# Reordered issue lists on five engines, and two PSUM banks swapped, in a cross-attention layer

## The chip, the cores and the metric

The kernel runs on one core of a Trainium2 chip. A core has TensorE (matrix products), VectorE, ScalarE and GpSimdE, and SyncE, whose queue issues all DMAs here. The metric is the device time of one execution in microseconds (us).

## What is computed

One encoder layer with cross attention, 128 sequences of 128 tokens of 256 features, 16 heads of 16, all float32:

```python
q = heads(query @ Wq + bq); k = heads(key @ Wk + bk); v = heads(values @ Wv + bv)
scores = where(j < i, q @ k.T / 4, -1e30)
attn = softmax(scores); attn[:, :, 0, :] = 0
x = layer_norm(query + attn @ v @ Wo + bo) * ln1_g + ln1_b
out = layer_norm(x + relu(x @ W1 + b1) @ W2 + b2) * ln2_g + ln2_b
```

## The kernel before

The work is cut into 64 groups of two sequences (256 tokens). It is a software pipeline over groups, with no loop on the chip: each engine has its own list of steps, a function `iteration(it)` that is written out for `it` from -3 to 68 and skips groups that don't exist. In one iteration the steps of several groups stand side by side: attention of group `it` (eight units of four heads: `scores`, `maxima`, `exponentials`, `reciprocals`, `normalise`, `probs_transpose`), projections of group `it + 1`, transposes of the inputs of group `it + 2`, `attend` and `out_project` of group `it - 1`, and the feed-forward part of group `it - 2`. The engines run their lists independently, and semaphores alone hold them together; `it` is only a label. An engine takes its instructions in the order of its list, so a step that waits holds all behind it.

Dense products are split: each operand is kept as a high part and a low rest (`xT`, `cT`, `zT`, `qT`, `kT`, `aT`, `hT`, all fp32r), and three products (`SPLIT`, line 29) stand for one. So a PSUM result is read twice: ScalarE writes the high part (`x_hi`, `c_hi`, `z_hi`, line 541; `q_hi`, `k_hi`, 562; `h_hi`, 584; `att_hi`, 593), and then VectorE the rest (`x_lo`, `c_lo`, `z_lo`, 678; `q_lo`, `k_lo`, 700; `att_lo`, 748). For the hidden layer VectorE writes the full value (`h_full`, 740) and GpSimdE subtracts (`h_lo`, 890).

The three PSUM banks of `ps_dense` are shared by twelve results; `BANK` says which bank holds which, and `HELD_BY` which result (and how many groups back) must have been taken before the bank may be written (`bank_free`, 306). `ps_scores` and `ps_probsT` have two banks each: unit m takes bank m % 2, `probs` has four buffers.

After attention, `norm1_sum` (782) adds the residual, `norm1_stats` (756) and `norm1_moments` (762, 764) give mean and variance, GpSimdE's `rstd1` (905) the reciprocal root, and `norm1` standardises `u1` in place with two instructions, one for each sequence (770): this is z1. TensorE's `z_transpose` (323) waits for both, and GpSimdE's `scale_z1` (911) and `offset_z1` (918) make the residual of the second half. The second norm has the same chain: `norm2_sum` (803), `norm2_stats`, `norm2_moments`, `rstd2` (924), `norm2` (770 too), `scale_z2` (930), `offset_z2` (935), `store` (268).

k goes to the stacked form that `scores` (445) reads by way of DRAM: `spill_k` (244) writes the high and the low part, `stack_k` (255) reads them back, four DMAs for part 0 and two for part 1, and `stack_q` (234) copies q within SBUF, six DMAs for each half. `scores` of unit 0 waits for the whole k stack. All of these, the loads of x, c and the residual's x, and `store` are issued by SyncE in the order of its list.

The new lists keep all functions and change only their order and their group offsets, and two entries of `BANK` with the matching `HELD_BY`.

Of the kernel before, what the change touches and what calls it, by code (L numbers as in the profile page):

```python
# [29 lines left out]

ITERATIONS = range(-3, NG + 5)

BANK = {"xT": 1, "zT": 0, "v": 2, "q": 1, "cT": 0, "f1_0": 0, "k": 0, "f1_1": 1, "f1_2": 2, "f1_3": 0,
        "wo": 1, "f2": 2}

HELD_BY = {"q": ("xT", 0), "f1_1": ("q", -3), "wo": ("f1_1", 1), "xT": ("wo", 3), "zT": ("cT", -3),
        "f1_0": ("zT", 0), "k": ("f1_0", 3), "f1_3": ("k", -3), "cT": ("f1_3", 4), "v": ("f2", 3),
        "f1_2": ("v", -2), "f2": ("f1_2", 0)}
TAKES = {"q": KC, "k": KC}

# [12 lines left out]
def encoder_layer(nc, x, ctx_in, Wq, bq, Wk, bk, Wv, bv, Wo, bo, ln1_g, ln1_b, W1, b1, W2, b2, ln2_g, ln2_b, out):  # L53
    ctx = ExitStack()
    with ctx:
# [153 lines left out]
        def _(sp):  # L209
# [10 lines left out]
            def next_x(g):  # L220
                if g > 0:
                    load_x(g)

            def next_c(g):
                if g > 0:
                    load_c(g)

            def stack_q(g, i):
                if exists(g):
                    sp.wait_ge(taken["q"], KC * (g + 1))  # L230
                    need(sp, s_scores, (g - 1) * UNITS)
                    for s, half in enumerate(QPART):
                        for j in (2 * i, 2 * i + 1):
                            sp.dma_start(f32(q_stack[g % 2][32 * s:32 * s + 32, j]),  # L234
                                         f32(qT[32 * j:32 * j + 32, half])).then_inc(s_qstack[i], 16)

            def spill_k(g, part):
                if exists(g):
                    if part == 0:
                        sp.wait_ge(s_hi["k"], KC * (g + 1))  # L240
                    else:
                        sp.wait_ge(taken["k"], KC * (g + 1))
                    need(sp, s_kstack, 16 * 2 * PARTS * (g - 1))
                    sp.dma_start(k_dram[g % 2, part].rearrange("c p t -> p c t"), f32(kT[:, part])).then_inc(s_kspill[part], 16)

            def stack_k(g, part):
                if exists(g):
                    sp.wait_ge(s_kspill[part], 16 * (g + 1))
                    need(sp, s_scores, (g - 1) * UNITS)
                    if g == 0:  # L250
                        sp.wait_ge(s_kzero, 2)
                    for s, half in enumerate(KPART):
                        if half == part:
                            for e in range(2):
                                sp.dma_start(f32(k_stack[g % 2][32 * s + DK * e:32 * s + DK * (e + 1), :, e, :]),  # L255
                                             k_rows[g % 2, part, e]).then_inc(s_kstack, 16)
                    if g == 0 and part == 1:
                        load_weight(5)

            def load_residual(g):  # L260
                if exists(g):
                    need(sp, taken["wo"], g)
                    sp.dma_start(x_res[:], x_v[g]).then_inc(s_xres, 16)

            def store(g):
                if exists(g):
                    sp.wait_ge(s_o, g + 1)
                    sp.dma_start(out_v[g], o_tok[:]).then_inc(s_out, 16)
# [4 lines left out]
                    sp.dma_start(raw, dram_v[:, c:c + n, :]).then_inc(s_w[i], 16)  # L273

            def iteration(it):
                store(it - 4)
                load_residual(it)
                stack_k(it + 1, 1)
                stack_q(it + 1, 1)
                stack_q(it + 2, 0)  # L280
                spill_k(it + 2, 0)
                next_c(it + 3)
                spill_k(it + 2, 1)
                next_x(it + 3)
                stack_k(it + 2, 0)

            load_weight(0)
            load_x(0)
# [14 lines left out]
        def _(pe):  # L303
# [73 lines left out]
            def z_transpose(g):  # L377
                if exists(g):
                    pe.wait_ge(s_z1, GB * (g + 1))
                    transposes(g, "zT", u1)  # L380
# [95 lines left out]
            def iteration(it):  # L476
                scores(it, 0)
                z_transpose(it - 2)
                probs_transpose(it - 1, 5)
                q_project(it + 1)  # L480
                scores(it, 1)
                probs_transpose(it - 1, 6)
                ff_up(it - 2, 0)
                scores(it, 2)
                v_project(it)
                ff_up(it - 2, 1)
                probs_transpose(it - 1, 7)
                scores(it, 3)
                k_project(it + 1)
                ff_up(it - 2, 2)  # L490
                probs_transpose(it, 0)
                scores(it, 4)
                attend(it - 1)
                probs_transpose(it, 1)
                ff_up(it - 2, 3)
                scores(it, 5)
                out_project(it - 1)
                probs_transpose(it, 2)
                ff_down(it - 2, 0)
                scores(it, 6)  # L500
                c_transpose(it + 2)
                ff_down(it - 2, 1)
                probs_transpose(it, 3)
                scores(it, 7)
                x_transpose(it + 2)
                ff_down(it - 2, 2)
                probs_transpose(it, 4)
                ff_down(it - 2, 3)

            for it in ITERATIONS:  # L510
                iteration(it)
# [3 lines left out]
        def _(act):  # L515
# [78 lines left out]
                      .then_inc(s_hi["att"], 1)  # L594

            def iteration(it):
                take_probsT(it - 1, 6)
                h_hi(it - 2, 1)
                exponentials(it, 2)
                take_probsT(it - 1, 7)  # L600
                k_hi(it + 1)
                exponentials(it, 3)
                att_hi(it - 1)
                h_hi(it - 2, 2)
                take_probsT(it, 0)
                h_hi(it - 2, 3)
                exponentials(it, 4)
                take_probsT(it, 1)
                exponentials(it, 5)
                c_hi(it + 2)  # L610
                take_probsT(it, 2)
                exponentials(it, 6)
                x_hi(it + 2)
                take_probsT(it, 3)
                exponentials(it, 7)
                z_hi(it - 1)
                take_probsT(it, 4)
                exponentials(it + 1, 0)
                q_hi(it + 2)
                take_probsT(it, 5)  # L620
                h_hi(it - 1, 0)
                exponentials(it + 1, 1)

            for it in ITERATIONS:
                iteration(it)
# [3 lines left out]
        def _(dve):  # L629
# [187 lines left out]
                    standardise(1, u2, g, s_rs2, s_z2)  # L817

            def iteration(it):
                reciprocals(it - 1, 7)  # L820
                z_lo(it - 2)
                norm2_sum(it - 3)
                maxima(it, 1)
                norm2_stats(it - 3)
                q_lo(it + 1)
                reciprocals(it, 0)
                maxima(it, 2)
                h_full(it - 2, 0)
                norm2_moments(it - 3)
                take_v(it)  # L830
                reciprocals(it, 1)
                maxima(it, 3)
                h_full(it - 2, 1)
                norm2(it - 3)
                reciprocals(it, 2)
                k_lo(it + 1)
                maxima(it, 4)
                reciprocals(it, 3)
                att_lo(it - 1)
                h_full(it - 2, 2)  # L840
                maxima(it, 5)
                h_full(it - 2, 3)
                norm1_sum(it - 1)
                reciprocals(it, 4)
                norm1_stats(it - 1)
                maxima(it, 6)
                norm1_moments(it - 1)
                reciprocals(it, 5)
                c_lo(it + 2)
                maxima(it, 7)  # L850
                norm1(it - 1)
                reciprocals(it, 6)
                x_lo(it + 2)
                maxima(it + 1, 0)

            for it in ITERATIONS:
                iteration(it)
# [3 lines left out]
        def _(pool):  # L861
# [73 lines left out]
                    nc.gpsimd.tensor_tensor(o_tok[:], o_tok[:], row(be2_row), ALU.add).then_inc(s_o, 1)  # L935

            def iteration(it):
                normalise(it - 1, 2)
                normalise(it - 1, 3)
                h_lo(it - 3, 2)  # L940
                h_lo(it - 3, 3)
                normalise(it - 1, 4)
                rstd1(it - 2)
                offset_z1(it - 3)
                normalise(it - 1, 5)
                scale_z2(it - 4)
                normalise(it - 1, 6)
                offset_z2(it - 4)
                scale_z1(it - 2)
                normalise(it - 1, 7)  # L950
                residual(it - 1)
                normalise(it, 0)
                rstd2(it - 3)
                h_lo(it - 2, 0)
                normalise(it, 1)
                h_lo(it - 2, 1)

            for it in ITERATIONS:
                iteration(it)
# [27 lines left out]
```

## Time and profile before

| | us |
|---|---|
| median of 3 runs (lowest to highest) | 1736.67 (1733.97 to 1752.82) |
| profiled execution | 1736.67 |
| its span, first to last instruction | 1734.9 |
| TensorE matmul busy | 1678.8 (97%) |
| VectorE busy | 1548.2 (89%) |
| ScalarE busy | 1421.8 (82%) |
| GpSimdE busy | 1352.7 (78%) |

The span is what the trace covers; the device time has 1.8 us more around it. Busy time counts an instruction from its start to its end, and neighbours on an engine overlap by some hundredths, so a step's length is best read from start to start. Matmuls are pipelined: a product lasts about 0.28 us, and the next starts 0.12 us after it.

### The profile page before, as it was taken

To read this page: it belongs to the slowest core of one execution; us is meant where nothing else is said; L and a number is where in the kernel's file an instruction comes from. 1 tells how busy PE (TensorE), PEld (TensorE's weight loads), DVE (VectorE), ACT (ScalarE), POOL (GpSimd) and SP (SyncE) were. 2 spreads that over 40 slices of the span, in tenths; PEclk is the share of its full clock that TensorE was granted. 3 is DMA by queue.
4 is the path that set the end of the run, shared out by engine and by line. 5 is a ranking of instruction groups with operands and counts; after the bars stand their busy time and mean duration, and the time that the engine had idled before them with its cause. 6 is when DMAs were issued, how large, how long until landed. Compare 5 with 4: busy or idle time off the path is not lost.

```text
span 1734.9 us, 54149 instructions
## 1 busy us (share of the span) xinstructions
PE 1678.8 (97%) x17184; PEld 1650.1 (95%) x17184; DVE 1548.2 (89%) x6744; ACT 1421.8 (82%) x5633; POOL 1352.7 (78%) x1230
## 2 busy tenths in 40 slices
PE   5699999999999999999999999999999999999996
PEld 4599999999999999999999999999999999999996
DVE  5689999999999999999999999999999989989985
ACT  2788888888888888888888888888888888888882
POOL 2468788788778778888878788788878878878886
PEclk7899999999999999999999999999999999999998
DMA  6645644654654554564564564564564564564530
GB/s 173 131 110 107 140 120 110 138 128 105 136 136 101 132 138 100 131 142 101 126 144 101 125 144 102 123 143 105 122 143 104 122 142 109 116 140 104 126 75 25
DMA packets 202619, 209.09 MB, mean 121 GB/s; under 512 B 26976, under 2 KB 177504, under 8 KB 202336
## 3 DMA queue, kind: packets, MB, share of 16 engines
q1 hardware_dynamic: 202336, 205.63, 51.8%
q8 instruction: 140, 2.29, 0.6%
q14 instruction: 143, 1.17, 0.3%
HBM read 104.87 MB, written 50.33 MB: 89 GB/s over the span
## 4 chain that ended last, share of the span: by engine, by line
PE 94%; DMA 2%; DVE 1%; issue 1%; SPq 1%; POOL 1%; ACT 0%; POOLq 0%; DVEq 0%; ACTq 0%
PE ps_dense L350 31%; PE ps_dense L340 31%; PE ps_probsT L455 13%; PE ps_scores L445 7%; PE ps_att L469 7%; PE ps_dense L323 5%; DMA k_stack<-k_spill 1%; SPq L234 1%; DVE probs L637 0%; DMA q_stack<-qT 0%; DMA k_spill<-kT 0%; DVE ps_scores L670 0%; POOL hT L890 0%; SPq L255 0%; DMA probs<-in_L_xattn_Wq_dram 0%
## 5 line engine op out<-in xcount | busy, mean ns | idle before, releaser
L524 ACT ACTIVATE probs<-ps_scores,negmax 128x128 f32<-128x128 f32 x2048 | 732.6, 392 | 14.8 <-DVE negmax L670 14.5
L882 POOL TENSOR_TENSOR probs<-probs,recip 128x512 f32<-128x512 f32 x512 | 533.5, 1042 | 142.6 <-DVE recip L664 142.6
L670 DVE CUSTOM_DVE_ANT_0 ps_scores<-ps_scores,mask 128x128 f32<-128x128 f32 x2048 | 533.0, 323 | 105.5 <-PE ps_scores L445 104.4
L524 ACT ACTIVATION_READ_ACCUMULATOR probs<-ps_scores,negmax 128x1 f32 x2048 | 476.6, 233 | 0.0
L350 PE MATMUL ps_dense<-w,hT 128*128 128x256 f32 x3072 | 429.4, 290 | 2.2 <-DVE h_f L740 2.2
L890 POOL TENSOR_TENSOR hT<-h_f,hT 128x512 fp32r<-128x512 f32 x256 | 332.6, 1300 | 110.5 <-DVE h_f L740 110.5
L340 PE MATMUL ps_dense<-zT,w 128*128 128x256 f32 x3072 | 416.1, 285 | 1.8 <-DVE zT L678 1.5
L350 PEld LDWEIGHTS ps_dense<-w,hT 128*128 128x128 f32 x3072 | 384.2, 190 | 2.4 <-DVE h_f L740 2.4
L340 PEld LDWEIGHTS ps_dense<-zT,w 128*128 128x128 f32 x3072 | 380.6, 188 | 2.4 <-DVE zT L678 1.7
L455 PE MATMUL ps_probsT<-ident,probs 128*128 128x128 f32 x2048 | 312.3, 275 | 1.2 <-ACT probsT L536 0.8
L536 ACT ACTIVATE probsT<-ps_probsT 128x508 f32<-128x508 f32 x512 | 313.1, 612 | 0.0
L670 DVE DVE_READ_ACCUMULATOR2_ANT negmax<- 128x1 f32 x2048 | 292.4, 143 | 0.0
L770 DVE TENSOR_SCALAR u<-u,mv,rstd 128x256 f32<-128x256 f32 x256 | 262.2, 1063 | 1.6 <-POOL rstd L924 0.8
L584 ACT ACTIVATE hT<-ps_dense,b_col 128x256 fp32r<-128x256 f32 x512 | 214.8, 472 | 55.0 <-PE ps_dense L340 54.9
L455 PEld LDWEIGHTS ps_probsT<-ident,probs 128*128 128x128 f32 x2048 | 235.6, 141 | 14.4 <-issue 12.7
L445 PE MATMUL ps_scores<-k_stack,q_stack 96*128 96x256 f32 x1024 | 225.1, 302 | 22.2 <-DMA k_stack<-k_spill 13.1
L740 DVE TENSOR_SCALAR h_f<-ps_dense,b_col 128x256 f32<-128x256 f32 x512 | 224.0, 480 | 5.7 <-ACT hT L584 3.2
L445 PEld LDWEIGHTS ps_scores<-k_stack,q_stack 96*128 96x128 f32 x1024 | 158.2, 192 | 26.4 <-issue 20.7
L541 ACT ACTIVATE zT<-ps_dense 128x512 fp32r<-128x512 f32 x64 | 38.3, 598 | 109.9 <-PE ps_dense L323 109.9
L469 PE MATMUL ps_att<-probsT,v_sb 128*32 128x128 f32 x4096 | 125.1, 274 | 0.0
L911 POOL TENSOR_TENSOR y_b<-u,g_row 128x512 f32<-128x512 f32 x64 | 82.6, 1290 | 54.0 <-DVE u L803 53.9
L469 PEld LDWEIGHTS ps_att<-probsT,v_sb 128*32 128x32 f32 x4096 | 107.9, 110 | 8.5
(74 smaller groups left out, 2350.3 us busy)
## 6 DMA issues: line engine op xcount, KB each, us to landing
q_stack<-qT SPq DMA_DIRECT2D x768, 64.0 KB, 2.6
k_stack<-k_spill SPq DMA_DIRECT2D x384, 128.0 KB, 4.8
k_spill<-kT SPq DMA_DIRECT2D x128, 256.0 KB, 2.9
x_tok<-in_x_dram SPq DMA_DIRECT2D x64, 256.0 KB, 5.4
c_tok<-in_ctx_dram SPq DMA_DIRECT2D x64, 256.0 KB, 3.2
x_res<-in_x_dram SPq DMA_DIRECT2D x64, 256.0 KB, 5.2
out_dram<-o_tok SPq DMA_DIRECT2D x64, 256.0 KB, 5.5
probsT<-in_L_xattn_W_dram SPq DMA_DIRECT2D x1, 1024.0 KB, 8.0
```

Source lines behind the costliest of these rows:

```text
L340: last = nc.tensor.matmul(ps_dense[BANK[name]][:, i * GT:(i + 1) * GT], w[:, a, kc, ch * P:(ch + 1) * P], acts[:, c, kc, :], start=(n == 0 ...
L350: last = nc.tensor.matmul(ps_dense[BANK[name]][:, b * D:(b + 1) * D], acts[:, a, kc, b * S:(b + 1) * S], w[:, c, kc, :], start=(starts and ...
L445: last = nc.tensor.matmul(bank[:, 2 * i:2 * i + 2, :], q_stack[g % 2][:, j, c, b * S:(b + 1) * S], k_stack[g % 2][:, 4 * c + j, :, b * S:( ...
L455: last = nc.tensor.transpose(ps_probsT[m % 2][:, i, :], probs[:, m % 4, i, :], ident[:])
L469: last = nc.tensor.matmul(ps_att[32 * j:32 * j + 32, (c * GB + b) * S:(c * GB + b + 1) * S], v_sb[g % 2][:, b, 4 * c + j, e:e + 2, :], pro ...
L524: last = nc.scalar.activation(probs[:, m % 4, i, :], ps_scores[m % 2][:, i, :], ACT.Exp, bias=negmax[:, m % 4, i:i + 1], scale=-1.0, accum ...
L536: nc.scalar.activation(probsT[:, (g * UNITS + m) % NPT, :, 1:S], ps_probsT[m % 2][:, :, 1:S], ACT.Copy).then_inc(s_pTsb, 1)
L670: last = nc.vector.tensor_tensor_reduce(ps_scores[m % 2][:, i, :], ps_scores[m % 2][:, i, :], mask[:], -1.0, -MASKED, ALU.add, ALU.min, ac ...
L740: last = nc.vector.tensor_scalar(h_f32[:, n % 2, i, :], ps_dense[BANK[f"f1_{n}"]][:, i * GT:(i + 1) * GT], b1_col[:, 2 * n + i:2 * n + i + ...
L770: nc.vector.tensor_scalar(u[:, b, :], u[:, b, :], mv[:, n, b, 0:1], rstd[:, n, b:b + 1], ALU.subtract, ALU.mult).then_inc(s_z, 1)
L882: nc.gpsimd.tensor_tensor(probs[:, m % 4], probs[:, m % 4], recip[:, m % 4, :].unsqueeze(2).broadcast_to([P, 4, S]), ALU.mult)\
L890: nc.gpsimd.tensor_tensor(hT[:, 1, 2 * n:2 * n + 2, :], h_f32[:, n % 2], f32(hT[:, 0, 2 * n:2 * n + 2, :]), ALU.subtract).then_inc(s_hlo[n ...
```

## The change

It reorders the lists of the five engines, and gives `f1_3` bank 1 in place of 0 and `wo` bank 0 in place of 1. In words, for what follows: on TensorE the last quarter of the feed-forward's second product, `ff_down(.., 3)`, moves into the next iteration, right behind `z_transpose`; `x_transpose` moves ahead of `scores(it, 7)`, next to `c_transpose` and `probs_transpose(it, 3)`. On VectorE `c_lo` moves behind `maxima(it, 7)` (written as `c_lo(it + 1)` at the start of the next iteration), ahead of `norm1`. ScalarE keeps its order but for `h_hi` 1 and 3 and `c_hi`. On GpSimdE `scale_z2` comes ahead of unit 5's `normalise`, `h_lo` 2 and 3 and `offset_z1` come in the same iteration as the steps that feed them. On SyncE both parts of `stack_k` follow each other, and `load_residual` and `store` come behind `stack_q(.., 1)`.

```diff
--- before.py
+++ after.py
@@ -30,11 +30,11 @@
 
 ITERATIONS = range(-3, NG + 5)
 
-BANK = {"xT": 1, "zT": 0, "v": 2, "q": 1, "cT": 0, "f1_0": 0, "k": 0, "f1_1": 1, "f1_2": 2, "f1_3": 0,
-        "wo": 1, "f2": 2}
-
-HELD_BY = {"q": ("xT", 0), "f1_1": ("q", -3), "wo": ("f1_1", 1), "xT": ("wo", 3), "zT": ("cT", -3),
-        "f1_0": ("zT", 0), "k": ("f1_0", 3), "f1_3": ("k", -3), "cT": ("f1_3", 4), "v": ("f2", 3),
+BANK = {"xT": 1, "zT": 0, "v": 2, "q": 1, "cT": 0, "f1_0": 0, "k": 0, "f1_1": 1, "f1_2": 2, "f1_3": 1,
+        "wo": 0, "f2": 2}
+
+HELD_BY = {"q": ("xT", 0), "f1_1": ("q", -3), "f1_3": ("f1_1", 0), "xT": ("f1_3", 4), "zT": ("cT", -3),
+        "f1_0": ("zT", 0), "k": ("f1_0", 3), "wo": ("k", -2), "cT": ("wo", 3), "v": ("f2", 3),
         "f1_2": ("v", -2), "f2": ("f1_2", 0)}
 TAKES = {"q": KC, "k": KC}
 
@@ -273,16 +273,16 @@
                     sp.dma_start(raw, dram_v[:, c:c + n, :]).then_inc(s_w[i], 16)
 
             def iteration(it):
-                store(it - 4)
-                load_residual(it)
-                stack_k(it + 1, 1)
-                stack_q(it + 1, 1)
-                stack_q(it + 2, 0)
-                spill_k(it + 2, 0)
                 next_c(it + 3)
+                next_x(it + 3)
                 spill_k(it + 2, 1)
-                next_x(it + 3)
                 stack_k(it + 2, 0)
+                stack_k(it + 2, 1)
+                stack_q(it + 2, 1)
+                load_residual(it + 1)
+                store(it - 2)
+                stack_q(it + 3, 0)
+                spill_k(it + 3, 0)
 
             load_weight(0)
             load_x(0)
@@ -476,36 +476,36 @@
             def iteration(it):
                 scores(it, 0)
                 z_transpose(it - 2)
+                ff_down(it - 3, 3)
                 probs_transpose(it - 1, 5)
                 q_project(it + 1)
                 scores(it, 1)
+                ff_up(it - 2, 0)
                 probs_transpose(it - 1, 6)
-                ff_up(it - 2, 0)
                 scores(it, 2)
                 v_project(it)
+                probs_transpose(it - 1, 7)
                 ff_up(it - 2, 1)
-                probs_transpose(it - 1, 7)
                 scores(it, 3)
                 k_project(it + 1)
-                ff_up(it - 2, 2)
                 probs_transpose(it, 0)
                 scores(it, 4)
                 attend(it - 1)
+                ff_up(it - 2, 2)
                 probs_transpose(it, 1)
-                ff_up(it - 2, 3)
                 scores(it, 5)
                 out_project(it - 1)
+                ff_up(it - 2, 3)
                 probs_transpose(it, 2)
+                scores(it, 6)
                 ff_down(it - 2, 0)
-                scores(it, 6)
+                probs_transpose(it, 3)
                 c_transpose(it + 2)
+                x_transpose(it + 2)
+                scores(it, 7)
                 ff_down(it - 2, 1)
-                probs_transpose(it, 3)
-                scores(it, 7)
-                x_transpose(it + 2)
+                probs_transpose(it, 4)
                 ff_down(it - 2, 2)
-                probs_transpose(it, 4)
-                ff_down(it - 2, 3)
 
             for it in ITERATIONS:
                 iteration(it)
@@ -594,21 +594,24 @@
                       .then_inc(s_hi["att"], 1)
 
             def iteration(it):
+                take_probsT(it - 1, 5)
+                h_hi(it - 2, 0)
+                exponentials(it, 1)
                 take_probsT(it - 1, 6)
-                h_hi(it - 2, 1)
                 exponentials(it, 2)
                 take_probsT(it - 1, 7)
                 k_hi(it + 1)
                 exponentials(it, 3)
                 att_hi(it - 1)
+                h_hi(it - 2, 1)
+                take_probsT(it, 0)
                 h_hi(it - 2, 2)
-                take_probsT(it, 0)
-                h_hi(it - 2, 3)
                 exponentials(it, 4)
                 take_probsT(it, 1)
+                h_hi(it - 2, 3)
                 exponentials(it, 5)
+                take_probsT(it, 2)
                 c_hi(it + 2)
-                take_probsT(it, 2)
                 exponentials(it, 6)
                 x_hi(it + 2)
                 take_probsT(it, 3)
@@ -617,9 +620,6 @@
                 take_probsT(it, 4)
                 exponentials(it + 1, 0)
                 q_hi(it + 2)
-                take_probsT(it, 5)
-                h_hi(it - 1, 0)
-                exponentials(it + 1, 1)
 
             for it in ITERATIONS:
                 iteration(it)
@@ -817,41 +817,41 @@
                     standardise(1, u2, g, s_rs2, s_z2)
 
             def iteration(it):
+                c_lo(it + 1)
+                norm1(it - 2)
+                reciprocals(it - 1, 6)
+                x_lo(it + 1)
+                maxima(it, 0)
                 reciprocals(it - 1, 7)
                 z_lo(it - 2)
                 norm2_sum(it - 3)
+                norm2_stats(it - 3)
                 maxima(it, 1)
-                norm2_stats(it - 3)
+                norm2_moments(it - 3)
                 q_lo(it + 1)
                 reciprocals(it, 0)
                 maxima(it, 2)
                 h_full(it - 2, 0)
-                norm2_moments(it - 3)
+                reciprocals(it, 1)
                 take_v(it)
-                reciprocals(it, 1)
                 maxima(it, 3)
-                h_full(it - 2, 1)
+                reciprocals(it, 2)
                 norm2(it - 3)
-                reciprocals(it, 2)
+                maxima(it, 4)
                 k_lo(it + 1)
-                maxima(it, 4)
                 reciprocals(it, 3)
                 att_lo(it - 1)
+                h_full(it - 2, 1)
+                maxima(it, 5)
                 h_full(it - 2, 2)
-                maxima(it, 5)
-                h_full(it - 2, 3)
                 norm1_sum(it - 1)
                 reciprocals(it, 4)
                 norm1_stats(it - 1)
+                h_full(it - 2, 3)
                 maxima(it, 6)
+                reciprocals(it, 5)
                 norm1_moments(it - 1)
-                reciprocals(it, 5)
-                c_lo(it + 2)
                 maxima(it, 7)
-                norm1(it - 1)
-                reciprocals(it, 6)
-                x_lo(it + 2)
-                maxima(it + 1, 0)
 
             for it in ITERATIONS:
                 iteration(it)
@@ -935,25 +935,25 @@
                     nc.gpsimd.tensor_tensor(o_tok[:], o_tok[:], row(be2_row), ALU.add).then_inc(s_o, 1)
 
             def iteration(it):
-                normalise(it - 1, 2)
-                normalise(it - 1, 3)
-                h_lo(it - 3, 2)
                 h_lo(it - 3, 3)
-                normalise(it - 1, 4)
                 rstd1(it - 2)
-                offset_z1(it - 3)
+                scale_z2(it - 4)
                 normalise(it - 1, 5)
-                scale_z2(it - 4)
+                offset_z2(it - 4)
                 normalise(it - 1, 6)
-                offset_z2(it - 4)
+                normalise(it - 1, 7)
                 scale_z1(it - 2)
-                normalise(it - 1, 7)
                 residual(it - 1)
                 normalise(it, 0)
                 rstd2(it - 3)
+                offset_z1(it - 2)
+                normalise(it, 1)
+                normalise(it, 2)
                 h_lo(it - 2, 0)
-                normalise(it, 1)
+                normalise(it, 3)
                 h_lo(it - 2, 1)
+                h_lo(it - 2, 2)
+                normalise(it, 4)
 
             for it in ITERATIONS:
                 iteration(it)
```

## Rows read from the trace of the kernel before

**Rows 1.** Busy time by stretch: us, busy and count of each engine, clock, DMA:

```profile
136.92:1642.12 1505.20, 1500.29 (x15546) 1479.21 (x15545) 1384.31 (x6091) 1285.98 (x5104) 1216.77 (x1103) 1.00 0.54 123
```

**Rows 2.** Timeline of TensorE, 162.5 to 162.9: start, us, line, what:

```profile
162.74 0.34 PE L445 MATMUL ps_scores<-k_stack,q_stack 96*128 96x256 f32 x1
```

**Rows 3.** The page's part on DMA issues: size of one, median us to landing:

```profile
k_stack<-k_spill SPq DMA_DIRECT2D x384, 128.0 KB, 4.8
```

**Rows 4.** Timeline of SyncE's queue, 850 to 904:

```profile
874.51 0.36 SPq L244 DMA_DIRECT2D k_spill<-kT  x1
...
880.66 0.89 SPq L255 DMA_DIRECT2D k_stack<-k_spill  x2
```

**Rows 5.** Timeline of TensorE, 850 to 880:

```profile
857.43 0.48 PE L445 MATMUL ps_scores<-k_stack,q_stack 96*128 96x256 f32 x2
857.75 0.60 PE L323 MATMUL ps_dense<-ident,x_tok 128*128 128x128 f32 x4
...
859.62 0.60 PE L455 MATMUL ps_probsT<-ident,probs 128*128 128x128 f32 x4
859.97 1.68 PE L350 MATMUL ps_dense<-w,hT 128*128 128x256 f32 x12
861.49 0.44 PE L445 MATMUL ps_scores<-k_stack,q_stack 96*128 96x256 f32 x2
861.77 0.60 PE L323 MATMUL ps_dense<-ident,u 128*128 128x128 f32 x4
862.21 0.60 PE L455 MATMUL ps_probsT<-ident,probs 128*128 128x128 f32 x4
...
867.81 1.59 PE L340 MATMUL ps_dense<-zT,w 128*128 128x256 f32 x12
...
869.91 1.54 PE L340 MATMUL ps_dense<-cT,wk 128*128 128x256 f32 x12
```

**Rows 6.** Timeline of VectorE, 850 to 880 (in brackets idle time before, and releaser):

```profile
851.00 0.88 DVE L740 TENSOR_SCALAR h_f<-ps_dense,b_col 128x256 f32<-128x256 f32 x2
851.86 0.30 DVE L670 CUSTOM_DVE_ANT_0 ps_scores<-ps_scores,mask 128x128 f32<-128x128 f32 x1
...
856.36 0.24 DVE L762 BATCH_NORM_AGGREGATE mv<-stats 128x2 f32<-128x6 f32 x2
856.64 0.17 DVE L764 TENSOR_SCALAR var_eps<-mv 128x2 f32<-128x2 f32 x1
...
857.95 0.30 DVE L670 CUSTOM_DVE_ANT_0 ps_scores<-ps_scores,mask 128x128 f32<-128x128 f32 x1 [0.49 <-PE ps_scores L445]
...
858.91 2.37 DVE L770 TENSOR_SCALAR u<-u,mv,rstd 128x256 f32<-128x256 f32 x2
861.20 0.17 DVE L664 RECIPROCAL recip<-sums 128x4 f32<-128x4 f32 x1
...
863.04 0.69 DVE L678 TENSOR_TENSOR zT<-ps_dense,zT 128x512 fp32r<-128x512 f32 x1
...
871.86 1.77 DVE L770 TENSOR_SCALAR u<-u,mv,rstd 128x256 f32<-128x256 f32 x2
```

**Rows 7.** Timeline of GpSimdE, 850 to 880:

```profile
856.89 0.69 POOL L905 TENSOR_TENSOR rstd<-var_eps,neg_half 128x2 f32<-128x2 f32 x1 [0.83 <-DVE var_eps L764]
857.54 1.29 POOL L918 TENSOR_TENSOR y_b<-y_b,be_row 128x512 f32<-128x512 f32 x1
858.77 1.05 POOL L882 TENSOR_TENSOR probs<-probs,recip 128x512 f32<-128x512 f32 x1
859.77 1.36 POOL L930 TENSOR_TENSOR o_tok<-u,g_row 128x512 f32<-128x512 f32 x1
...
871.15 1.04 POOL L882 TENSOR_TENSOR probs<-probs,recip 128x512 f32<-128x512 f32 x1
872.15 1.32 POOL L890 TENSOR_TENSOR hT<-h_f,hT 128x512 fp32r<-128x512 f32 x1
```

**Rows 8.** Timeline of ScalarE, 850 to 880:

```profile
869.43 0.84 ACT L584 ACTIVATE hT<-ps_dense,b_col 128x256 fp32r<-128x256 f32 x2 [0.35 <-PE ps_dense L340]
```

## The prediction

> **What bounds the kernel now.** I read four views, in this order. First the busy time of each engine over the long middle stretch: between the first score product of group 4 and that of group 62, TensorE is busy for 1500.3 of 1505.2 us at a granted clock of 1.00, the higher of its two levels (2.4 GHz), while the next engine, VectorE, has 1384.3 [rows 1]. The reader is to see that 58 iterations cost 25.95 us each (1505.20/58) and that TensorE is the bound in all of them. Second, an undisturbed iteration is 25.82 us (the first score product of group 4 starts at 136.92, that of group 5 at 162.74) [rows 1, 2], so the stretch holds 1505.2 - 58*25.82 = 7.6 us over that. These are waits of a few score products for the k stack, whose second half is issued at 880.66, 6.7 us ahead of the next iteration's first score product (861.49 + one iteration is 887.3), and the page has 4.8 us from such an issue to its landing [rows 3 to 5].
>
> Third, the timeline of TensorE inside one iteration, to see whether its order has a price of its own. Four transposes take 0.44 from start to start when four others follow (861.77 to 862.21), and 0.35 when products follow (859.62 to 859.97), but then the step behind them is longer by what they saved: twelve dense products take 1.52 (859.97 to 861.49) where twelve by 0.12 are 1.44 [rows 5]. So transposes cost 0.44 in either order, and regrouping the same 17184 products changes TensorE's own time by about nothing: 25.8 us before and after. I put 0.1 us an iteration on this either way, from single gaps of 0.04 between neighbours (the score step behind transposes is 0.32, that behind products 0.28, 857.43 and 861.49). The change can thus win only the 7.6 us, and the fill and drain, and can lose wherever a wait opens on TensorE's queue.
>
> Fourth, the timelines of VectorE, ScalarE and GpSimdE, for the slack of each thing that TensorE waits for. The smallest slack on an engine is that of z1: norm1 ends at 858.91 + 2.37 = 861.28, the transposes of z start at 861.77 [rows 5, 6]. That is 0.49 us.
>
> **The change part by part.** No instruction is added or removed; all is order. I go along the waits of TensorE in the new order, counting from F, the start of ff_up(it-2, 3), because everything before F has more than half a us to spare (att_lo ahead of out_project is the closest, some 0.6 us).
>
> *TensorE.* From F to the last score step S7 there are now ff_up, 1.59 (867.81) less the 0.16 by which pipelined products overlap the next step (859.97 + 1.68 - 861.49), 1.43, transposes 0.35, score step after transposes 0.32, ff_down 0 at 1.44, then three sets of transposes in a row, 0.44 + 0.44 + 0.35: S7 = F + 4.77. From S7 to z: 0.32, ff_down 1 1.44, transposes 0.35, ff_down 2 1.52, score step 0.28: z could start at S7 + 3.91 = F + 8.68 [rows 5]. Before, the way from S7 to z was 861.77 - 857.43 = 4.34: it had x_transpose in it, which now stands ahead of S7. TensorE gets to z 0.43 us sooner.
>
> *VectorE between S7 and z.* Before: maxima 7 started 0.52 after S7 (857.95), took 0.96 and was followed by norm1. Now c_lo stands between them: it is the same subtraction as z_lo, 0.69 less the 0.08 by which neighbours overlap, 0.61. norm1 starts at S7 + 0.52 + 0.96 + 0.61 = S7 + 2.09 = F + 6.86 [rows 6].
>
> *GpSimdE against norm1.* norm1 is two TENSOR_SCALARs from SBUF to SBUF. Beside GpSimdE's normalise and scale_z2 the pair takes 2.37 (858.91), and the other norm, beside a normalise that was 0.7 us old, 1.77 (871.86) [rows 6, 7]. The first pair ends at 861.28, 0.15 after scale_z2 (859.77 + 1.36), the second at 873.63, 0.16 after h_lo (872.15 + 1.32). I read it so: each of the two VectorE instructions ends 0.15 after the GpSimdE instruction that runs when it starts; in the first pair these are normalise and scale_z2, whole, in the second the last third of a normalise and h_lo. So what counts is which GpSimdE instruction runs when each starts. In the new order: h_full 3 starts after ScalarE's h_hi 3 (F + 1.62, as 869.43 to 867.81, two instructions 0.84, hand-over 0.03) at F + 2.49; it takes 0.86 (851.00 to 851.86), maxima 6 0.96, the reciprocal 0.17 less 0.08, bn_aggr 0.28 (856.36 to 856.64): var_eps starts at F + 4.68 [rows 5, 6, 8]. GpSimdE's rstd1 starts 0.25 later, takes 0.65, scale_z2 (as 857.54 to 858.77, or its 1.29) 1.23 to 1.25: normalise 5 starts at F + 6.81 to 6.83 [rows 7]. norm1 comes at F + 6.86, so it finds normalise 5 just begun, 0.04 us old where it was 0.14 old before (858.91 against 858.77). The pair then lasts 2.37 + 0.10 = 2.47: the first instruction to the end of normalise 5, the second to the end of offset_z2. z1 is there at F + 9.33, with a hand-over F + 9.38 (0.05 taken, as between other engines), against F + 8.68 for TensorE: a wait of 0.70 us in each iteration. Behind it in TensorE's queue stand the carried-over ff_down(it-3, 3), the transposes of unit 5 and q_project; nothing hides it, since TensorE is the bound and all that is after F hangs on TensorE.
>
> It is counted for 60 iterations (in the first two there is no norm2 or scale_z2, at the end TensorE waits anyhow): 60*0.70 = 42 us.
>
> The Trainium skill (SBUF — State Buffer, SBUF: two separate sides) describes the port pair of VectorE and GpSimdE as an exclusive lock that goes to whichever starts first and is held for the whole instruction. By that rule the tie above decides all: 42 us if normalise 5 starts first, 0 if norm1 does. The two durations 2.37 and 1.77 agree with a lock.
>
> *ScalarE.* c_hi stays ahead of exponentials 6 while c_transpose moved behind ff_down 0 and transposes 3: c starts at F + 3.97, c_hi 0.64 later, exponentials 6 ends at about F + 6.5. The next iteration's first score step wants it at F + 8.4: hidden by ff_down 1 and 2, 1.9 us of cover. z_hi and q_hi wait for TensorE as before.
>
> *GpSimdE.* h_lo 2 and 3 move up by almost an iteration; h_lo 3 ends near F + 4.7, ff_down 2 wants it at F + 6.9. The offset of z1 moves behind the residual, a full iteration ahead of its use. Cost nothing, cover over 1 us each.
>
> *The SyncE queue.* What must land by the first score step is the k stack. k_project is now 16.0 us ahead of that step (17.4 before: 887.3 - 869.91), k_lo still ends some 4.6 after its start (the spill is issued at 874.51), so the second spill is 1.5 us later relative to the need. But the second half of the stack no longer queues behind store and load_residual, whose wait for norm1_sum held it to 880.66, 6.7 us ahead of the need; it can now go as soon as the spill has landed, 7 to 8 us ahead, and with less beside it [rows 4, 5]. The later c and x loads have nearly an iteration to land, the residual's load has over 4 us. Bounds: at best the 7.6 us of waits vanish; at worst the stack is 1.5 us late in each of 60 iterations, 90 us. I take a gain of 5.
>
> *Fill and drain.* The order of the first loads, splits and products is the same. In the drain ff_up 3 waits for ff_up 1's bank and offset_z1 stands ahead of h_lo, against z being followed at once by work: 0, within 3 us.
>
> **Sum.** Span 1734.9 + 42 - 5 = 1771.9. The profiled execution took 1736.67, 1.8 above its span and equal to the median of the three runs; so 1773.7, say 1773.5.
>
> **The rivals.**
> 2. *The k stack comes late* in the new order, or another hand-over with about 0.6 us of slack (att_lo ahead of out_project) closes: half a us to 1 us an iteration, with or without the wait at z: 1765 to 1800.
> 3. *Faster by over 1%.* It would need 17 us; the 7.6 of waits and the 137 us ahead of the middle stretch and the 93 behind it would have to give it. Nothing in the diff shortens the fill.
>
> **How the numbers follow.** Wait at z of 0.4 to 0.8 us: 0.60, giving 1756 to 1783, and 1773.5 as the likeliest. Tie won: 0.28, 1728 to 1738. Stack or another wait: 0.09. Faster by over 1%: 0.03. About 1% is what a measurement of this kernel tells from no change. Faster 0.03; same 0.28; slower 0.69. The range must take in the tie won, which holds more than 2 in 10: 1729 to 1788; the likeliest case alone has 1756 to 1783.
>
> **What would show it.** Right: TensorE's transposes of u (L323) wait for VectorE's u (L770) some 60 times, 0.7 us each; the iteration is 26.5 us; norm1's pair lasts near 2.5; fewer waits for the k stack. Wrong: the iteration stays at 25.82 with norm1's pair near 1.3 (rival 1), or score products wait for the k stack (rival 2), or the same products take another time in the new order, which would strike at the third view.

## The result, and the profile after

The changed kernel takes 1766.17 us (median of 4 runs, 1765.77 to 1766.79), against 1736.22 before (median of 4 runs, 1733.97 to 1752.82). It is slower by 30 us, 1.7%. Over all runs, 23 of the changed kernel (1764.46 to 1770.44) and 4 of the one before, the ratio is 1.0158, with a 95% interval of 1.0135 to 1.0182. The prediction was 1773.5, slower, with a range of 1729 to 1788. The profiled execution of the changed kernel took 1769.79 us, its span is 1768.0, 33.1 more than the span before.

What TensorE waited for in the middle stretch, from the first score step of group 4 to that of group 62 (131.80 to 1673.08 now), in the list of waits of the changed kernel (us in total, times, longest; PE is TensorE's products and PEld its loading of the operand that stays, DVE is VectorE, POOL GpSimdE, SPq SyncE's queue):

```profile
PEld ps_dense L323 <- DVE u L770: 41.9, 58, 0.7
PE ps_dense L323 <- DVE u L770: 30.0, 58, 0.5
PEld ps_dense L340 <- issue: 11.5, 58, 0.2
```

The same list of the kernel before, for its stretch (136.92 to 1642.12):

```profile
PEld ps_probsT L455 <- issue: 11.5, 58, 0.2
PEld ps_scores L445 <- issue: 6.6, 10, 1.6
PE ps_scores L445 <- issue: 4.8, 7, 1.4
```

The transposes of z now wait for norm1 in every one of the 58 iterations (41.9/58 = 0.72 us each), and no score step waits any more. The busy time by stretch of the changed kernel, to hold against [rows 1]:

```profile
131.80:1673.08 1541.28, 1511.32 (x15546) 1479.98 (x15545) 1365.34 (x6091) 1282.90 (x5106) 1225.98 (x1103) 1.00 0.53 120
```

58 iterations take 1541.3 us, 26.57 each, where they took 25.95. The clock is at its higher level in both, so the new waits cost no clock.

The timeline of TensorE, from ff_up(it-2, 3) (the point F) to z, to hold against [rows 5]:

```profile
867.54 1.58 PE L340 MATMUL ps_dense<-zT,w 128*128 128x256 f32 x12
...
871.94 0.60 PE L323 MATMUL ps_dense<-ident,x_tok 128*128 128x128 f32 x4
872.29 0.48 PE L445 MATMUL ps_scores<-k_stack,q_stack 96*128 96x256 f32 x2
...
875.90 0.40 PE L445 MATMUL ps_scores<-k_stack,q_stack 96*128 96x256 f32 x2
876.82 0.44 PE L323 MATMUL ps_dense<-ident,u 128*128 128x128 f32 x2 [0.52 <-DVE u L770]
```

VectorE and GpSimdE in the same iteration, to hold against [rows 6, 7]:

```profile
872.11 0.18 DVE L764 TENSOR_SCALAR var_eps<-mv 128x2 f32<-128x2 f32 x1
872.81 0.30 DVE L670 CUSTOM_DVE_ANT_0 ps_scores<-ps_scores,mask 128x128 f32<-128x128 f32 x1 [0.52 <-PE ps_scores L445]
...
873.77 0.69 DVE L678 TENSOR_TENSOR cT<-ps_dense,cT 128x512 fp32r<-128x512 f32 x1
874.38 2.38 DVE L770 TENSOR_SCALAR u<-u,mv,rstd 128x256 f32<-128x256 f32 x2
```

```profile
873.04 1.29 POOL L930 TENSOR_TENSOR o_tok<-u,g_row 128x512 f32<-128x512 f32 x1
874.29 1.04 POOL L882 TENSOR_TENSOR probs<-probs,recip 128x512 f32<-128x512 f32 x1
875.29 1.32 POOL L935 TENSOR_TENSOR o_tok<-o_tok,be_row 128x512 f32<-128x512 f32 x1
```

The last score step stands at F + 4.75, normalise 5 starts at F + 6.75, norm1 at F + 6.84, 0.09 behind it, and its pair ends at 876.76, 0.15 after offset_z2 (875.29 + 1.32 = 876.61). z follows 0.06 later, at F + 9.28; it stands 0.92 behind the score step just ahead of it (875.90), where it stood 0.28 behind [rows 5].

Where the 33.1 us of span are:

| | before | after | difference |
|---|---|---|---|
| up to the first score step of group 4 | 136.92 | 131.80 | -5.1 |
| 58 iterations without the waits of score steps | 58 x 25.82 = 1497.6 | 58 x 26.574 = 1541.3 | +43.7 |
| waits of score steps in them | 7.6 | 0 | -7.6 |
| from group 62's first score step to the end | 92.8 | 94.9 | +2.1 |

### The profile page after: what moved, and what is told of

The parts are those of the page before. It is cut to its first block, busy times and chain, and to the rows that moved or that the text cites. A ratio compares the mean times of both kernels' runs of the same rounds, so it can differ in the third digit from the quotient of the medians.

```text
span 1768.0 us, 54149 instructions
## 1 busy us (share of the span) xinstructions
PE 1690.4 (96%) x17184; PEld 1651.3 (93%) x17184; DVE 1529.6 (87%) x6744; ACT 1418.4 (80%) x5633; POOL 1362.2 (77%) x1230
## 4 chain that ended last, share of the span: by engine, by line
PE 79%; DVE 15%; DMA 2%; POOL 2%; SPq 1%; issue 1%; POOLq 0%; ACT 0%; DVEq 0%; ACTq 0%
PE ps_dense L340 30%; PE ps_dense L350 20%; PE ps_probsT L455 11%; DVE u L770 8%; PE ps_att L469 6%; PE ps_scores L445 6%; PE ps_dense L323 5%; DVE ps_scores L670 3%; DVE cT L678 2%; DVE negmax L670 1%; SPq L234 1%; DMA k_stack<-k_spill 1%; POOL hT L890 1%; DMA k_spill<-kT 1%; DVE probs L637 0%
## 5 line engine op out<-in xcount | busy, mean ns | idle before, releaser
L340 PE MATMUL ps_dense<-zT,w 128*128 128x256 f32 x3072 | 419.4, 286 | 2.1 <-DVE h_f L740 2.0
L350 PE MATMUL ps_dense<-w,hT 128*128 128x256 f32 x3072 | 417.2, 285 | 0.6 <-POOL hT L890 0.4
L340 PEld LDWEIGHTS ps_dense<-zT,w 128*128 128x128 f32 x3072 | 383.1, 189 | 14.9 <-issue 14.7
L536 ACT ACTIVATE probsT<-ps_probsT 128x508 f32<-128x508 f32 x512 | 318.1, 622 | 0.8 <-PE ps_probsT L455 0.8
L455 PE MATMUL ps_probsT<-ident,probs 128*128 128x128 f32 x2048 | 308.6, 274 | 0.1
L670 DVE DVE_READ_ACCUMULATOR2_ANT negmax<- 128x1 f32 x2048 | 287.3, 140 | 0.0
L445 PE MATMUL ps_scores<-k_stack,q_stack 96*128 96x256 f32 x1024 | 235.4, 312 | 15.7 <-DMA k_stack<-k_spill 11.7
L770 DVE TENSOR_SCALAR u<-u,mv,rstd 128x256 f32<-128x256 f32 x256 | 242.9, 989 | 2.1 <-POOL rstd L924 1.3
L340 PE MATMUL ps_dense<-xT,wq 128*128 128x256 f32 x768 | 109.6, 295 | 4.9 <-DVE xT L678 4.9
L562 ACT ACTIVATE kT<-ps_dense,bk_col 128x256 fp32r<-128x256 f32 x128 | 53.7, 470 | 65.1 <-PE ps_dense L340 65.1
```

The lines of the kernel that those rows point to most:

```text
L340: last = nc.tensor.matmul(ps_dense[BANK[name]][:, i * GT:(i + 1) * GT], w[:, a, kc, ch * P:(ch + 1) * P], acts[:, c, kc, :], start=(n == 0 ...
L350: last = nc.tensor.matmul(ps_dense[BANK[name]][:, b * D:(b + 1) * D], acts[:, a, kc, b * S:(b + 1) * S], w[:, c, kc, :], start=(starts and ...
L445: last = nc.tensor.matmul(bank[:, 2 * i:2 * i + 2, :], q_stack[g % 2][:, j, c, b * S:(b + 1) * S], k_stack[g % 2][:, 4 * c + j, :, b * S:( ...
L455: last = nc.tensor.transpose(ps_probsT[m % 2][:, i, :], probs[:, m % 4, i, :], ident[:])
L536: nc.scalar.activation(probsT[:, (g * UNITS + m) % NPT, :, 1:S], ps_probsT[m % 2][:, :, 1:S], ACT.Copy).then_inc(s_pTsb, 1)
L670: last = nc.vector.tensor_tensor_reduce(ps_scores[m % 2][:, i, :], ps_scores[m % 2][:, i, :], mask[:], -1.0, -MASKED, ALU.add, ALU.min, ac ...
```

## The experiments

Ratios are to the kernel before, as run beside them: 1735.8 us for three (scale_z2 behind normalise 6, c_lo late in the old order, the old list of SyncE), 1735.3 for the other four. "The iteration" is always the time from the first score step of group 4 to that of group 62 (the middle), over 58.

**c_lo behind norm1.** VectorE's list of the changed kernel:

```diff
-                c_lo(it + 1)
                 norm1(it - 2)
+                c_lo(it + 1)
```

> The changed kernel with c_lo behind norm1 instead of ahead of it on VectorE. In the changed kernel norm1 starts at 874.38, 0.09 after GpSimdE's normalise 5 (874.29), so its two instructions outlast normalise 5 and offset_z2 (2.38 us) and TensorE's transposes of z wait from 876.18 to 876.82, 0.64 us. My theory: norm1 now starts 0.61 sooner, at 873.77, while scale_z2 runs; its first instruction ends 0.15 after scale_z2, its second 0.15 after normalise 5, at 875.5, and there is no wait for z. The iteration goes from 26.57 to 25.93, the time to 1766 - 61*0.64 = 1727. Rival (the new order of TensorE's list or another hand-over costs the time): the iteration stays over 26.3, the time over 1755.

Measured: 1733.17 us, ratio 0.9989 (0.9975 to 1.0003), no clear difference from the kernel before. The iteration is 26.00, the middle 1507.8. The wait for norm1 is gone, and the rival with it, but against the expectation 0.07 an iteration and 6 us of the whole are left over. VectorE and TensorE:

```profile
856.16 1.76 DVE L770 TENSOR_SCALAR u<-u,mv,rstd 128x256 f32<-128x256 f32 x2
857.84 0.68 DVE L678 TENSOR_TENSOR cT<-ps_dense,cT 128x512 fp32r<-128x512 f32 x1
```

```profile
858.29 0.40 PE L445 MATMUL ps_scores<-k_stack,q_stack 96*128 96x256 f32 x2
858.66 0.63 PE L323 MATMUL ps_dense<-ident,u 128*128 128x128 f32 x4
```

z1 is there at 857.92, and z starts only at 858.66, 0.37 behind the score step, just after c_lo ends at 858.52. zT shares PSUM bank 0 with cT (`HELD_BY`: zT after cT, three groups back), so c_lo must have taken cT before z may be written. The trace names no releaser here; that z waits for c_lo is read from the code and from the 0.14 us between them, about what lies between q_lo's end and the product that waits for it in the next experiment (0.15). Moving c_lo behind norm1 thus exchanges a wait of 0.7 for one of some 0.13 (0.37 less the 0.24 from score step to z that the third experiment has). The edit made this wait: with c_lo ahead of norm1 it ended at 874.46, more than 2 us ahead of z.

**scale_z2 and offset_z2 behind normalise 7.** GpSimdE's list of the changed kernel:

```diff
-                scale_z2(it - 4)
                 normalise(it - 1, 5)
-                offset_z2(it - 4)
                 normalise(it - 1, 6)
                 normalise(it - 1, 7)
+                scale_z2(it - 4)
+                offset_z2(it - 4)
```

> The changed kernel with scale_z2 and offset_z2 behind normalise 7 on GpSimdE; VectorE's list is untouched, so norm1 starts as late as in the changed kernel. Lock theory: normalise 5 is over before norm1 starts, GpSimdE then waits for the reciprocals of unit 6 that stand behind norm1, so norm1 runs alone: the pair takes 0.85 instead of 2.38, no wait for z, iteration 25.93, time 1727 (up to 1735 if the later GpSimdE list makes a wait elsewhere). Rival (c_lo ahead of norm1 alone is the cause, GpSimdE has no part): the pair stays at 2.4 and the time at 1766.

Measured: 1775.96 us, ratio 1.0226 (1.0207 to 1.0245), iteration 26.70. The time is a miss, by 41 us of the whole; norm1's pair did what was expected. VectorE:

```profile
875.27 0.73 DVE L770 TENSOR_SCALAR u<-u,mv,rstd 128x256 f32<-128x256 f32 x2
```

```profile
DVE u L803 <- POOL o_tok L930: 113.5, 61, 1.9
PE ps_dense L340 <- DVE qT L700: 25.3, 59, 0.5
```

Alone, the pair takes 0.73 us (first fence, the timeline; second, the list of waits). But norm2_sum overwrites u2, which scale_z2 reads, and now waits 1.9 us for it in each of 61 iterations. VectorE has 3.0 us of idle time in an iteration of the changed kernel ((1541.28 - 1365.34)/58), but not all of it lies here: q_lo, which stands behind norm2_sum in VectorE's list, comes late, and a product of TensorE now waits for q_lo in 59 iterations (second line). It is a new wait in the place of the old one.

**scale_z2 behind normalise 6.** The same edit, with the new wait taken out:

```diff
-                scale_z2(it - 4)
                 normalise(it - 1, 5)
-                offset_z2(it - 4)
                 normalise(it - 1, 6)
+                scale_z2(it - 4)
                 normalise(it - 1, 7)
+                offset_z2(it - 4)
```

> The changed kernel with scale_z2 behind normalise 6 and offset_z2 behind normalise 7 on GpSimdE. With both behind normalise 7 (a_z2_late) norm1's pair fell to 0.73 us, but norm2_sum waited 1.87 us in each iteration for scale_z2, which frees u2. Here scale_z2 can run between the reciprocals of units 6 and 7 and is over before norm2_sum wants it. Lock theory: the pair stays at 0.73 to 0.85, neither wait is left, the iteration is 25.85 to 26.0 and the time 1722 to 1732. Rival (VectorE's list with c_lo ahead of norm1 is too late whatever GpSimdE does, or the longer iteration of a_z2_late had another cause): over 1755.

Measured: 1725.49 us, ratio 0.9937 (0.9917 to 0.9956), iteration 25.86.

```profile
853.31 0.73 DVE L770 TENSOR_SCALAR u<-u,mv,rstd 128x256 f32<-128x256 f32 x2
```

```profile
851.98 1.04 POOL L882 TENSOR_TENSOR probs<-probs,recip 128x512 f32<-128x512 f32 x1
854.20 1.04 POOL L882 TENSOR_TENSOR probs<-probs,recip 128x512 f32<-128x512 f32 x1 [1.19 <-DVE recip L664]
```

GpSimdE (second fence) is idle from 853.02 to 854.20, all the time that norm1's pair runs. The lists of TensorE, VectorE, ScalarE and SyncE are those of the changed kernel; only which GpSimdE instructions stand beside norm1 differs. So two things are shown at once: the wait for z is GpSimdE's doing as much as VectorE's, and TensorE's new order, rid of it, costs 25.86 against 25.82 an iteration. In every iteration of the middle z starts 0.24 behind the score step ahead of it, where it was 0.92 in the changed kernel: the wait was 0.68. With all that hangs on it, it is worth 26.57 - 25.86 = 0.71 us.

**x_transpose back behind the last score step.** TensorE's list of the changed kernel:

```diff
-                x_transpose(it + 2)
                 scores(it, 7)
+                x_transpose(it + 2)
```

> The changed kernel with x_transpose behind the last score step again, as before the change; nothing else. The score step comes 0.43 us sooner, z is wanted at the same place. Lock theory: norm1 starts 0.43 sooner, 0.34 ahead of normalise 5, so it only sees the rest of scale_z2 and normalise 5 and ends 1.2 us sooner: no wait for z, iteration 25.93, time 1727. Rival (a plain chain, in which every step keeps its length): the wait shrinks by the 0.43 gained, from 0.64 to 0.21, and the time is 1766 - 61*0.43 = 1740.

Measured: 1722.52 us, ratio 0.9917 (0.9899 to 0.9936), iteration 25.80. It is 13 us below the kernel before and 44 below the changed one, by one line, and level with the kernel before with SyncE's new list (1723.10, below). VectorE, then GpSimdE:

```profile
850.20 0.69 DVE L678 TENSOR_TENSOR cT<-ps_dense,cT 128x512 fp32r<-128x512 f32 x1
850.81 1.59 DVE L770 TENSOR_SCALAR u<-u,mv,rstd 128x256 f32<-128x256 f32 x2
```

```profile
849.90 1.30 POOL L930 TENSOR_TENSOR o_tok<-u,g_row 128x512 f32<-128x512 f32 x1
851.16 1.08 POOL L882 TENSOR_TENSOR probs<-probs,recip 128x512 f32<-128x512 f32 x1
852.21 1.33 POOL L935 TENSOR_TENSOR o_tok<-o_tok,be_row 128x512 f32<-128x512 f32 x1
```

norm1 starts 0.35 ahead of normalise 5 where it started 0.09 behind it, and its pair ends 0.16 after normalise 5 (851.16 + 1.08) and not after offset_z2. A shift of 0.44 us in the start is worth 1.23 in the end: 0.44, and 0.79 by which the pair is shorter. The plain chain, in which steps keep their lengths, said 1740 and falls by 17 us.

**SyncE's list alone.** The kernel before with the changed list of SyncE:

```diff
-                store(it - 4)
-                load_residual(it)
-                stack_k(it + 1, 1)
-                stack_q(it + 1, 1)
-                stack_q(it + 2, 0)
-                spill_k(it + 2, 0)
                 next_c(it + 3)
-                spill_k(it + 2, 1)
                 next_x(it + 3)
+                spill_k(it + 2, 1)
                 stack_k(it + 2, 0)
+                stack_k(it + 2, 1)
+                stack_q(it + 2, 1)
+                load_residual(it + 1)
+                store(it - 2)
+                stack_q(it + 3, 0)
+                spill_k(it + 3, 0)
```

> The kernel before with the changed kernel's list of SyncE alone. My theory: the second half of the k stack no longer stands behind store and load_residual, so the waits of score products for the stack in the middle (7.6 us in 58 iterations before) go, and, if the fill's gain is SyncE's too, the first score step of group 4 comes up to 5 us sooner (131.8 instead of 136.9). Time 1729 without the gain in the fill, 1724 with it. Rival (the waits went because k and the stack have more time in the longer iteration, or through TensorE's order): no change within 2 us, 1736.

Measured: 1723.10 us, ratio 0.9922 (0.9907 to 0.9937). The middle stretch, in the list of waits (130.73 to 1628.29), has one wait of TensorE left, 0.2 us in each iteration, which the kernel before has too (and the changed kernel, as L340 <- issue):

```profile
PEld ps_probsT L455 <- issue: 11.5, 58, 0.2
```

58 iterations take 1497.56, 25.82 each, and group 4's first score step comes at 130.73 instead of 136.92. Both gains are SyncE's.

**c_lo late in the old order.** The kernel of the last experiment, with this as well:

```diff
-                c_lo(it + 2)
                 maxima(it, 7)
+                c_lo(it + 2)
```

> The kernel before with the changed kernel's list of SyncE (1723.1 us, iteration 25.82) and c_lo moved from ahead of maxima 7 to behind it, so that norm1 starts 0.61 us later, with TensorE's list as before. Lock theory: in the kernel before norm1's first instruction starts 0.14 after normalise and waits for its end anyhow; started 0.61 later it ends at the same instant, and the second still waits for the end of scale_z2. z1 is not later by more than 0.05, the 0.49 of slack stays, time 1723. Rival (a plain chain in which the pair keeps its 2.37 us): z1 is 0.61 later against 0.49 of slack, a wait of 0.12 to 0.17 in 60 iterations, 1731 to 1733.

Measured: 1723.83 us, ratio 0.9926 (0.9909 to 0.9943), the iteration 25.82 as without the edit. VectorE, GpSimdE and z on TensorE:

```profile
801.68 0.69 DVE L678 TENSOR_TENSOR cT<-ps_dense,cT 128x512 fp32r<-128x512 f32 x1
802.28 1.76 DVE L770 TENSOR_SCALAR u<-u,mv,rstd 128x256 f32<-128x256 f32 x2
```

```profile
801.54 1.05 POOL L882 TENSOR_TENSOR probs<-probs,recip 128x512 f32<-128x512 f32 x1
802.54 1.35 POOL L930 TENSOR_TENSOR o_tok<-u,g_row 128x512 f32<-128x512 f32 x1
```

```profile
804.50 0.60 PE L323 MATMUL ps_dense<-ident,u 128*128 128x128 f32 x4
```

norm1 starts 0.74 behind normalise where it had started 0.14 behind it [rows 6, 7], lasts 1.76 and not 2.37, and ends at 804.04, 0.46 ahead of z, as before (0.49). Starting 0.61 later costs nothing. So c_lo ahead of norm1 is harmless by itself; it costs because the other lists moved too.

**The old list of SyncE in the changed kernel.** The edit of SyncE's list alone, the other way round.

> The changed kernel with the list of SyncE of before. If SyncE's list alone makes the gain in the fill and the end of the waits for the k stack, both are given back here: the first score step of group 4 at about 137 instead of 131.8, and waits of score products for the k stack of 5 to 15 us in the middle stretch (k_project is 1.4 us nearer to the score step than before the change, so at least the 7.6 of before): 1766 + 5 + 5 to 15 = 1776 to 1786. Rival (the longer iteration hides the stack): 1766 to 1771.

Measured: 1786.87 us, ratio 1.0289 (1.0262 to 1.0316), with a wide spread (1781 to 1792). In the list of waits of the middle stretch (136.31 to 1683.83):

```profile
PEld ps_scores L445 <- issue: 27.1, 39, 1.6
PE ps_scores L445 <- issue: 19.2, 26, 1.4
PEld ps_dense L323 <- DVE u L770: 18.6, 34, 0.8
PE ps_dense L323 <- DVE u L770: 11.2, 27, 0.6
```

Score steps wait in 39 of 58 iterations, where 10 did before: with k_project nearer to them, the old list is too late. Waits of 5 to 15 us were expected; the list has 27.1 (PEld) and 19.2 (PE). The rival is out. Most of the fill's gain is gone too (136.31 against 131.80). The wait for z is left in only 34 iterations, so part of the score steps' wait seems to be paid out of it: the middle is 6.2 us longer than in the changed kernel (1547.5), the whole 21 (11 by the spans of the profiled executions).

## Why the prediction was right, and where it was not

**The wait at z** was the forecast's main step and it held: its place, its cause and its size (0.68 us of wait for 0.70, and 58 x 0.71 = 41 us of the 43.7 in the table above for 42). S7 at F + 4.75 (4.77 predicted), norm1 at F + 6.84 (6.86), normalise 5 at F + 6.75 (6.81 to 6.83), the pair 2.38 us (2.47), z at F + 9.28 (9.38), 0.71 us an iteration by the experiment with scale_z2 behind normalise 6. The size gained by two misses that cancel: z1 was ready 0.1 sooner than predicted (F + 9.22 for 9.33), and TensorE could have been there 0.08 sooner (876.14, F + 8.60, for 8.68). Normalise 5 was 0.09 ahead of norm1, not 0.04, so rival 1 lost the tie. That it did is in part luck: the starts of normalise 5 and norm1 came out 0.06 to 0.08 and 0.02 off, as much as the margin of 0.04 that the forecast rested on. How much hung on it, x_transpose back shows: 0.44 us sooner, and the whole wait is gone. At which shift below 0.44 the tie turns, no run shows, and none shows when an instruction asks for the port, which the prediction held against rival 1.

**TensorE's own order** was put at nothing, within 0.1: 25.86 against 25.82, so 58 x 0.04 = 2 us.

**The waits for the k stack** were put at a gain of 5, between 7.6 and a loss of 90. All 7.6 went. The cause was right: SyncE's list alone does it, and the old list brings them back fourfold in the changed kernel (27.1 us of waits in its list, against 6.6 before). The term was mis-sized by 2.6.

**The fill** is the step that failed. "The order of the first loads, splits and products is the same", the text said, and put 0; rival 3 had it that nothing in the diff shortens the fill. The profile has -5.1, and SyncE's list alone gives 6.2 (136.92 to 130.73). I had priced SyncE's list in the middle and not in the fill. Half of the gain comes at group 2, by the same queueing as in the middle. The first score step of group 2 on TensorE, and SyncE's queue ahead of it, before:

```profile
83.42 0.76 PE L445 MATMUL ps_scores<-k_stack,q_stack 96*128 96x256 f32 x2 [4.46 <-DMA k_stack<-k_spill]
```

```profile
76.61 0.39 SPq L263 DMA_DIRECT2D x_res<-in_x_dram  x1
77.10 1.27 SPq L255 DMA_DIRECT2D k_stack<-k_spill  x2
```

and in the changed kernel:

```profile
78.98 0.77 PE L445 MATMUL ps_scores<-k_stack,q_stack 96*128 96x256 f32 x2 [0.91 <-DMA k_stack<-k_spill]
```

```profile
69.69 3.53 SPq L255 DMA_DIRECT2D k_stack<-k_spill  x6
```

Before, the second half of the stack stood behind load_residual, which SyncE could issue only after norm1_sum (it ends at 76.6); now all six DMAs go from 69.69 on. The old list in the changed kernel brings the wait back (3.70, the step at 82.73). From group 1's first score step to group 2's it is 25.6 us before and 23.0 now, 2.6 of the 5.1. Another 1.8 is there already at group 1 (57.82 to 56.00), where load_residual did not hold the stack; by which DMA the list acts there is open.

**The drain** was put at 0 within 3 and cost 2.1.

The sum of the terms by the spans is -5.1 + 43.7 - 7.6 + 2.1 = 33.1, where the prediction had 42 - 5 = 37. The median came out 7.3 below 1773.5: 3.9 of it by these terms, less 0.2 of rounding, and 3.6 because the profiled execution of the changed kernel (1769.79) is that much slower than its median.

**On the lock.** The Trainium skill's rule (SBUF — State Buffer, SBUF: two separate sides) is that the port pair goes to whichever starts first and the other is fully blocked. The traces here agree with it: each of the two instructions of norm1 ends 0.15 us after the GpSimdE instruction it meets, in five versions (before, changed, c_lo behind norm1, x_transpose back, c_lo late in the old order), and the two take 0.73 together where there is none. Cut at 875.5, the timeline of the changed kernel shows the second instruction alone:

```profile
875.40 1.36 DVE L770 TENSOR_SCALAR u<-u,mv,rstd 128x256 f32<-128x256 f32 x1
```

It starts at 875.40, so with the usual overlap of 0.08 the first ended at 875.48, 0.15 after normalise 5 (874.29 + 1.04). That it is a port of SBUF at which the two engines meet is the page's statement; what the runs show is that the VectorE instruction ends a fixed 0.15 us after the GpSimdE one.

## What to carry to other kernels

Where VectorE's SBUF-to-SBUF instructions meet GpSimdE's, as norm1 does here, a step has no length of its own: it ends with a GpSimdE instruction. Moving its start by 0.4 to 0.6 us cost nothing in one place and 1.2 us in another, so read which instruction it meets, not how much idle time its engine has. When several lists are changed at once, price each queue by itself, in the fill too: here one list gained 12 us and the others together lost 43, and with one line put back the gain is left. Here the slack of 0.49 us in the view of before was the place to look.

## What was not expected of the hardware

The end of a VectorE pair is a staircase in its start: started 0.14 or 0.74 us behind the same normalise it ends at the same instant against z (0.45 to 0.49 of slack in both), and started 0.35 ahead or 0.09 behind, its end differs by 1.23 us. And two of the four edits that took the wait for z away made another: for bank 0, by way of c_lo behind norm1 (0.13 us), and for u2, by way of scale_z2 behind normalise 7 (1.9 us). Neither was visible as a wait in the profile before.
